# Two rotation tables instead of eight, a carried state turned between pairs of tiles, and q/k weights in two transfers

**Profiler page.** The page is one execution under the profiler, slowest core; times in us unless marked ns, Lnnn a source line. Parts: engine busy times, 40 slices in busy tenths (PEclk is TensorE's granted clock), DMA queues, the critical chain, the costliest instruction groups (busy, mean ns, idle before and its releaser), DMA issues.

```text
span 85.9 us, 2139 instructions; the slowest of 8 cores (80.6 to 85.9 us)
## 1 busy us (share of the span) xinstructions
PE 72.0 (84%) x798; PEld 58.0 (68%) x798; DVE 51.9 (60%) x147; ACT 44.2 (51%) x111; POOL 42.7 (50%) x70
## 2 busy tenths in 40 slices
PE   4995027899999984599999998999999999999520
PEld 4994015599988871499977867778786777765300
DVE  0005346874297443991034697766975699999670
ACT  4103001254733750346555697337699967679810
POOL 4006888058889540500006960474739961284570
PEclk9999975569999999858999999999999999999995
DMA  0600449836312199950000000000000102010133
GB/s 0 215 31 0 120 129 239 307 120 195 103 46 61 23 188 326 410 216 0 0 8 0 0 8 4 0 8 0 0 8 16 49 0 66 3 57 8 61 115 129
DMA packets 3834, 7.02 MB, mean 82 GB/s; under 512 B 624, under 2 KB 2032, under 8 KB 3824
## 3 DMA queue, kind: packets, MB, share of 16 engines
q1 hardware_dynamic: 3296, 5.32, 20.2%
q0 software_dynamic: 384, 1.05, 4.1%
q10 hardware_dynamic: 144, 0.52, 1.7%
HBM read 5.84 MB, written 1.05 MB: 80 GB/s over the span
## 4 chain that ended last, share of the span: by engine, by line
PE 46%; DMA 27%; POOL 9%; DVE 7%; issue 5%; ACT 2%; SPq 0%; POOLq 0%; DVEq 0%
DMA rot_sb<-in_rot_t 7%; DMA h<-in_table,ids_sb 7%; DMA wg_sb<-in_w_g 7%; DMA ids_sb<-in_ids 6%; PE bank_s L702 5%; PE bank_t L743 5%; PE bank_y L726 5%; PE bank_y L733 5%; PE bank_y L714 4%; PE bank_s L673 4%; PE bank_t L681 4%; POOL h L350 4%; PE bank_s L662 3%; DVE deq L569 2%; POOL qk_rot L376 2%
## 5 line engine op out<-in xcount | busy, mean ns | idle before, releaser
L381 POOL TENSOR_SCALAR_AFFINE_SELECT sT<-sT 128x768 f32<-128x768 f32 x8 | 7.0, 879 | 17.4 <-ACT sT L840 17.4
L376 POOL TENSOR_TENSOR qk_rot<-rot_cos,rot_sin 128x512 f32<-128x512 f32 x8 | 10.2, 1278 | 4.1 <-DVE rot_sin L503 4.1
L350 POOL DMA_INDIRECT h<-in_table,ids_sb x8 | 8.3, 1032 | 6.6 <-DMA ids_sb<-in_ids 5.1
L632 PE MATMUL bank_s<-ident,xhat 128*128 128x128 f32 x16 | 3.6, 314 | 6.8 <-DVE xhat L488 4.7
L840 ACT COPY sT<-bank_s 128x768 f32<-128x768 f32 x8 | 6.4, 800 | 4.3 <-PE bank_s L702 4.3
L826 ACT CAST xT_hi<-bank_s 128x256 fp32r<-128x256 f32 x8 | 3.0, 370 | 10.1 <-PE bank_s L632 10.1
L632 PEld LDWEIGHTS bank_s<-ident,xhat 128*128 128x128 f32 x16 | 2.2, 159 | 8.0 <-issue 5.0
L778 PE MATMUL bank_t<-zeros 128*128 128x128 f32 x40 | 6.6, 343 | 1.1 <-DVE zeros L577 1.1
L778 PEld LDWEIGHTS bank_t<-zeros 128*128 128x128 f32 x40 | 6.4, 256 | 1.1 <-DVE zeros L577 1.1
L400 POOL TENSOR_TENSOR h<-deq,h 128x256 f32<-128x256 f32 x7 | 5.1, 727 | 2.0 <-DVE deq L569 1.8
L821 ACT ACTIVATE xhat<-h,shift_sb,rstd_sb 128x256 f32<-128x256 f32 x6 | 3.6, 601 | 4.5 <-DVE shift_sb L481 4.5
(11 more groups left out here) (107 smaller groups left out, 200.7 us busy)
## 6 DMA issues: line engine op xcount, KB each, us to landing
rot_sb<-in_rot_t SPq DMA_DIRECT2D x8, 384.0 KB, 6.8
out<-h SPq DMA_DIRECT2D x8, 128.0 KB, 1.7
wqk_sb<-in_w_qk ACTq DMA_DIRECT2D x1, 512.0 KB, 5.4
wv_sb<-in_w_v SPq DMA_DIRECT2D x1, 256.0 KB, 3.6
wg_sb<-in_w_g SPq DMA_DIRECT2D x1, 256.0 KB, 5.6
wo_sb<-in_w_o SPq DMA_DIRECT2D x1, 256.0 KB, 6.8
rhs_sb<-in_rhs SPq DMA_DIRECT2D x1, 256.0 KB, 6.8
h<-in_table,ids_sb POOLq DMA_INDIRECT x8, 3.1
```

Of the source, the lines that this page charges most:

```text
L350: pool.indirect_dma_start(h0[:, t, 0:D], None, table, bass.IndirectOffsetOnAxis(ap=ids_sb[:, t:t + 1], axis=0))\
L376: nc.gpsimd.tensor_tensor(qk_rot[:, t % DEEP, :], rot_cos[:, t % RING, :], rot_sin[:, t % RING, :], ALU.add).then_inc(rot_added, 1)
L381: nc.gpsimd.affine_select(out=sT[:, t % RING, 0:ACT_BANKS, :, :], in_=sT[:, t % RING, 0:ACT_BANKS, :, :], compare_op=ALU.is_ge, fill=0.0, ...
L632: ins = pe.transpose(ps_xt[:, c, :], xhat[:, t % RING, c * P:c * P + P], ident[:, :])
```

**Timings so far.**

| what | value |
| --- | --- |
| time, median of 3 runs | 87.43 us (87.24 to 88.04) |
| the profiled execution: its time, its span | 87.67 us, 85.9 us |
| busy on the slowest core, 5: PE, DVE, ACT, POOL | 72.0, 51.9, 44.2, 42.7 us |
| TensorE's longest waits for data on core 5 | 4.7 us for the first normalised rows, 2.1 us for `xT_lo` at 33.2 us |
| the same wait for `xT_lo` on core 2 (span 80.7 us) | 0.5 us |
| VectorE's wait for a rotation table, core 5 | 2.7 us, once, at 31 us |
| DMA traffic | 7.02 MB, of it 3.0 MB rotation tables (8 transfers, median 6.8 us to landing) |
| queue of the q/k weights | 144 packets, 0.52 MB |

**Reference program.**

```python
h = concat(token_table[ids], category_table[ids])            # 8 x 1024 x 256
X = layernorm(h)
Q = xpos(X @ W_Q);  K = xpos(X @ W_K, downscale=True);  V = X @ W_V     # 8 heads of 32
# xpos at position n: pairs of columns turned by n*inv_freq, scaled by scale_vec ** (+-n/128)
Y = ((Q @ K.T) * D) @ V          # D[n,m] = gamma_h ** (n-m) for n >= m, else 0; no softmax
Yn = groupnorm_per_head(Y) * gn_weight + gn_bias
h = h + (silu(X @ W_G) * Yn) @ W_O
q, s = int8_per_row(layernorm(h));  r, t = int8_per_column(rhs)
h = h + (q @ r) * s * t
```

**Change tried.** Only the tables of positions 0 to 255 are kept: tiles 0, 2, 4, 6 use the first, tiles 1, 3, 5, 7 the second, so six of the eight transfers go (2.25 MB of 3.0). Positions then count from the start of a pair of tiles. The running sum is therefore brought into the next pair's frame by multiplying it with a 32 x 32 matrix per head: a new step `turn` on TensorE (8 small matmuls into `bank_t`) after tiles 1, 3 and 5, and `copy_turned` on ScalarE, whose result `recall` and `add_state` of tiles 2, 4 and 6 use. The matrices ride in `cols` (64 more columns). The q/k weights, one transfer of contiguous 4 KB per partition before, are two transfers, each of two 1 KB rows per partition. All orders but SyncE's are new.

```diff
+FRAME = 2
...
+        ps_turn = bank_t[:, D + 3 * HD:D + 3 * HD + HG * HD].rearrange("p (g d) -> p g d", d=HD)
...
-        rot_sb = sb("rot_sb", [P, TILES, 3 * D])
+        rot_sb = sb("rot_sb", [P, FRAME, 3 * D])
...
-        cols_sb = sb("cols_sb", [P, 2 * HG + P])
+        cols_sb = sb("cols_sb", [P, 2 * HG + P + HG * HD])
...
+        def state_before(t):
+            return state_turned[:, t, :, :] if t % FRAME == 0 else state_sum[:, t, :, :]
+
+        def after_state(after, t):
+            if t % FRAME == 0:
+                after(turned, t // FRAME)
+            else:
+                after(summed, t)
...
             load_rot(0)
             sp.dma_start(wg_sb[:, :, :], w_g).then_inc(loaded_g, 16)
-            sp.wait_ge(gathered[2], 16)
-            load_rot(1)
             sp.wait_ge(gathered[4], 16)
-            load_rot(2)
+            for t in range(1, FRAME):
+                load_rot(t)
             sp.dma_start(cols_sb[:, :], cols).then_inc(loaded_cols, 16)
             sp.wait_ge(gathered[7], 16)
-            load_rot(3)
             sp.dma_start(wo_sb[:, :, 0:D], w_o).then_inc(loaded_o, 16)
             sp.dma_start(rhs_sb[:, :, :], rhs).then_inc(loaded_rhs, 16)
-            for t in range(4, TILES):
-                load_rot(t)
...
             def rotate(t):
-                dve.wait_ge(loaded_rot[t], 16)
+                after(loaded_rot[t % FRAME], 16)
...
-                    dve.wait_ge(summed, t)
-                    nc.vector.tensor_tensor(state_sum[:, t + 1, :, :], ps_kv, state_sum[:, t, :, :], ALU.add)\
+                    after_state(after, t)
+                    nc.vector.tensor_tensor(state_sum[:, t + 1, :, :], ps_kv, state_before(t), ALU.add)\
...
             def bank_t_read():
                 after(rhs_fetched, issued["return_rhs"])
                 after(qk_copied, issued["transpose_qk"])
                 after(summed, issued["update"])
+                after(turned, issued["turn"])
...
+            def turn(t):
+                bank_t_read()
+                after(loaded_cols, 16)
+                after(summed, t + 1)
+                for g in range(HG):
+                    step = 2 * HG + P + g * HD
+                    for h in range(HPG):
+                        rows = slice(h * HD, h * HD + HD)
+                        ins = pe.matmul(ps_turn[rows, g, :], cols_sb[rows, step:step + HD], state_sum[rows, t + 1, g, :],
+                                        start=True, stop=True)
+                ins.then_inc(turn_done, 1)
...
             def high_of_qk(_):
-                act.wait_ge(loaded_qk, 16)
+                act.wait_ge(loaded_qk, 32)
...
+            def copy_turned(t):
+                act.wait_ge(turn_done, t // FRAME + 1)
+                nc.scalar.copy(state_turned[:, t + 1, :, :], ps_turn).then_inc(turned, 1)
...
-            act.dma_start(wqk_sb[:, :, :], w_qk).then_inc(loaded_qk, 16)
+            for m in range(2):
+                act.dma_start(wqk_sb[:, :, m * D:m * D + D], w_qk[:, :, m * D:m * D + D]).then_inc(loaded_qk, 16)
```

The new orders, where the turned state is made (TensorE, old above new):

```diff
-        return_rhs 0  gate_product 6  project_v 7  gate_product 7  project_qk_rest 5  update 1  scores 0
-        transpose_qk 2  project_qk 6  scores 1  retain 0  update 2  recall 1  transpose_qk 3  project_qk_rest 6
...
+        gate_product 6  project_v 7  gate_product 7  project_qk_rest 4  update 1  scores 0  turn 1  project_qk_rest 5
+        transpose_qk 2  project_qk 6  transpose_qk 3  project_qk_rest 6  scores 1  retain 0  recall 1  scores 2
...
+        project_qk_rest 7  variance 1  update 3  scores 4  turn 3  recall 2  recall 3  update 4  retain 2  update 5
+        retain 3  turn 5  variance 2  output 1  variance 3  scores 5  update 6  recall 4  transpose_qk 6  retain 4
```

More of the change, by code:

```diff
@@ L47 @@
     "tensor": """
[L48 to L52, removed]
@@ L53 @@
-        return_rhs 0  gate_product 6  project_v 7  gate_product 7  project_qk_rest 5  update 1  scores 0
-        transpose_qk 2  project_qk 6  scores 1  retain 0  update 2  recall 1  transpose_qk 3  project_qk_rest 6
-        variance 0  transpose_qk 4  retain 1  scores 2  transpose_qk 5  variance 1  project_qk 7  output 0  scores 3
-        recall 2  recall 3  update 3  retain 2  update 4  retain 3  update 5  scores 4  project_qk_rest 7  output 1
-        variance 2  variance 3  transpose_q 0  update 6  scores 5  transpose_qk 6  recall 4  recall 5  ffn 0
@@ L58 @@
[L58 to L61, removed]
+        transpose_x 0  project_qk 0  project_qk_rest 0  transpose_x 1  project_v 0  project_qk 1  project_v 1
@@ new lines @@
+        project_qk_rest 1  transpose_x 2  gate_product 0  project_qk 2  transpose_x 3  project_qk_rest 2  project_v 2
+        project_qk 3  gate_product 1  project_v 3  transpose_qk 0  transpose_x 4  gate_product 2  project_qk 4
+        transpose_x 5  update 0  project_qk_rest 3  gate_product 3  project_v 4  transpose_x 6  gate_product 4
+        transpose_qk 1  project_v 5  gate_product 5  transpose_x 7  project_qk 5  project_v 6  return_rhs 0
+        gate_product 6  project_v 7  gate_product 7  project_qk_rest 4  update 1  scores 0  turn 1  project_qk_rest 5
@@ new lines @@
+        transpose_qk 2  project_qk 6  transpose_qk 3  project_qk_rest 6  scores 1  retain 0  recall 1  scores 2
+        update 2  retain 1  transpose_qk 4  variance 0  scores 3  transpose_qk 5  project_qk 7  output 0
+        project_qk_rest 7  variance 1  update 3  scores 4  turn 3  recall 2  recall 3  update 4  retain 2  update 5
+        retain 3  turn 5  variance 2  output 1  variance 3  scores 5  update 6  recall 4  transpose_qk 6  retain 4
+        transpose_q 0  output 2  ffn 0  variance 4  transpose_q 1  output 3  scores 6  recall 5  recall 6  retain 5
@@ L62 @@
+        transpose_qk 7  ffn 1  variance 5  retain 6  scores 7  transpose_q 2  variance 6  output 4  recall 7
+        retain 7  output 5  ffn 2  variance 7  transpose_q 3  output 6  ffn 3  transpose_q 4  output 7  transpose_q 5
+        ffn 4  transpose_q 6  ffn 5  transpose_q 7  ffn 6  ffn 7""",
     "vector": """
         split_qk 0  stats1 0  aggregate1 0  stats1 1  aggregate1 1  normalise1 0  centre_v 0  split_low 0
-        normalise1 1  split_v 0  stats1 2  stats1 3  aggregate1 2  aggregate1 3  split_low 1  rotate 0  stats1 4
@@ L65 @@
[L65 to L74, removed]
@@ L75 @@
-        dequantise 3  row_scale 6  residual 7  row_inverse 6  row_maximum 7  row_scale 7  row_inverse 7  dequantise 4
-        dequantise 5  dequantise 6  dequantise 7  add_result 7""",
-    "scalar": """
[L78 to L89, removed]
@@ L90 @@
-    "gpsimd": """
[L91 to L97, removed]
+        normalise1 1  split_v 0  stats1 2  stats1 3  aggregate1 2  aggregate1 3  split_low 1  shift1 2  stats1 4
@@ new lines @@
+        stats1 5  aggregate1 4  rotate 0  aggregate1 5  split_low 2  rotate 1  stats1 6  split_low 3  shift1 3
+        stats1 7  split_low 4  aggregate1 6  aggregate1 7  split_low 5  shift1 4  rotate 2  add_state 0
+        quantise_rhs 0  split_low 6  split_low 7  rotate 3  add_state 1  centre_o 0  rotate 4  copy_masked 0
+        rotate 5  copy_masked 1  add_state 2  copy_masked 2  rotate 6  scale_y 0  gate_y 0  residual 0  copy_masked 3
+        row_maximum 0  add_state 3  scale_y 1  row_scale 0  gate_y 1  row_inverse 0  copy_masked 4  add_state 4
@@ new lines @@
+        add_state 5  rotate 7  residual 1  scale_y 2  add_state 6  copy_masked 5  gate_y 2  row_maximum 1
+        row_scale 1  scale_y 3  row_inverse 1  gate_y 3  residual 2  dequantise 0  scale_y 4  row_maximum 2
+        row_scale 2  residual 3  row_inverse 2  copy_masked 6  dequantise 1  scale_y 5  gate_y 4  gate_y 5
+        copy_masked 7  scale_y 6  residual 4  row_maximum 3  row_maximum 4  row_scale 3  row_scale 4  row_inverse 3
+        gate_y 6  row_inverse 4  residual 5  dequantise 2  row_maximum 5  scale_y 7  row_scale 5  gate_y 7
@@ new lines @@
+        residual 6  row_inverse 5  row_maximum 6  dequantise 3  row_scale 6  residual 7  row_inverse 6  row_maximum 7
+        row_scale 7  row_inverse 7  dequantise 4  dequantise 5  dequantise 6  dequantise 7  add_result 7""",
+    "scalar": """
+        high_of_qk 0  split_high 0  high_of_v 0  split_high 1  high_of_g 0  copy_v 0  normalise1 2  split_high 2
+        copy_v 1  normalise1 3  gate 0  split_high 3  copy_v 2  normalise1 4  gate 1  normalise1 5  split_high 4
+        gate 2  copy_qk 0  split_high 5  copy_v 3  normalise1 6  gate 3  split_high 6  copy_v 4  normalise1 7  gate 4
+        copy_v 5  copy_qk 1  rhs_rows 0  gate 5  split_high 7  copy_v 6  gate 6  fetch_rhs 0  copy_v 7  gate 7
+        copy_turned 1  copy_scores 0  copy_qk 2  copy_scores 1  square_y 0  copy_qk 3  copy_scores 2  copy_qk 4
+        rstd_y 0  square_y 1  copy_qk 5  copy_scores 3  rstd_y 1  copy_scores 4  copy_turned 3  sum_squares 0
+        square_y 2  copy_turned 5  rstd2 0  square_y 3  quantise 0  rstd_y 2  rstd_y 3  copy_qk 6  square_y 4
```

(60 more changed lines are left out.)

**Estimate beforehand.** The prediction took TensorE, fed late, to bound the kernel. It summed 87.4 - 3.8 (tables and clock) - 0.8 (start) + 0.9 (turns) = 83.7 us, lowered to 83.3 us for HBM relief, between 81.3 and 85.3 us.

**After the run.** Change in run time: -3.2%.

The kernel after takes 83.79 us (median of 4 runs, 83.69 to 83.93) against 87.34 us before (4 runs, 87.02 to 88.04): ratio 0.968, 95% interval 0.962 to 0.975.

The account below looks back on a forecast made before the run.

Parts of the forecast that it names:

- The table wait and the clock behind it are worth 3.8 us.: Middle of the slowest core: without the late rotation table, TensorE's 2.1 us wait and 1.7 us of slow clock go.
- The 1.7 us for the clock: Slowest core, behind TensorE's wait: 5 us at clock 0.66 would be about 1.7 us shorter at full clock.
- The start moves by 0.8 us.: Start: with 1 KB weight rows, ids and gathers come sooner until the weights' split bounds it; gain 0.8 us.
- Three turns cost 0.9 us.: Added turns: matmuls plus waits for VectorE and ScalarE, mostly covered by other steps; 0.3 us each, 0.9 us in all.
- Relief of HBM brings the ends together: All cores: less HBM load should bring their ends together, so 83.3 us was taken instead of 83.7 us.
- The strongest way to end slower: Turns: each locks `bank_t` through a round trip left open, 6.2 us lost, about 89.5 us; slower by over 1%: chance 0.02.

**Why the prediction was right, and where its terms were not.**

The forecast was 83.3 us, between 81.3 and 85.3, and the kernel takes 83.79 us against 87.34 us. The direction and the size were right; the split of the sum was not. Its two gains, 3.8 us for the tables and 0.8 us for the start, add up to the 4.5 us that both gave together only because one was too large and the other too small. The 0.9 us set aside for the turns came near the 0.8 us that the new orders lost. That the sum came out so well is luck.

**Main cause.** Two changes of the DMA traffic, of about equal weight (their intervals overlap), that end two kinds of lateness which strike some cores and spare others: late first rows, and a late rotation table. With both alone, under the old orders and without turning, the kernel took 82.97 us against 87.43 us. With six tables fewer alone it took 85.14 us, with the q/k weights in 1 KB rows alone 85.10 us. The slowest core sets the time: cores spread over 80.6 to 85.9 us before and over 81.1 to 82.0 us after.

**"The table wait and the clock behind it are worth 3.8 us."** The slowest core before had these waits, with a clock of 0.66 from 35 to 40 us behind them:

```profile
DVE rot_cos L502 <- DMA rot_sb<-in_rot_t: 2.7, 1, 2.7
PE bank_s L632 <- DVE xT_lo L493: 2.1, 1, 2.1
```

The mechanism is right: in the longest run of the kernel with 1 KB rows and eight tables, one core still shows TensorE waiting 2.6 us at 32 to 35 us and a clock of 0.66 in the five microseconds behind it, and both are gone without the tables. The step that failed is the size: it took one core's account for the kernel's. Taking away the table traffic alone gained 2.3 us, because other cores, late for another reason, then set the end (83.3 us of span on one that started at 12.6 us). The 1.7 us for the clock was that core's own too: core 3 before, where VectorE waited 2.1 us for a table and TensorE up to 1.5 us, kept a clock of 1.00 from 35 to 40 us.

**"The start moves by 0.8 us."** The forecast was that the ids, and the gathers with them, come sooner with the weights in 1 KB rows, until VectorE's split of the weights sets the start. That is right: the ids took 5.13 us on the slowest core before and 1.59 us on the slowest after, and VectorE now goes from the split of the weights to the first rows without a gap. But on two other late cores before (85.6 and 84.6 us of span) the ids took 3.5 and 3.6 us, against 3.3 us on a core of 81.3 us. The first tile's rows were there by 8.3 us, and the start waited 1.9 us for the second tile's rows, a wait that is gone too. The size was too small by two to three times: 2.3 us alone, and 1.6 us when taken out of the finished kernel. The forecast counted only the earlier instant. What makes up the rest is not shown. A candidate is the clock near the start, which stood at 0.66 from 10 to 20 us among the rows read and was not used: a core that began at 12.6 us had 0.58 and 0.74 in the two halves of that stretch, and over the eight cores it rose from 0.66 to 0.87 before to 0.83 to 1.00 after. Against it, two cores before that began at 10.5 and 10.6 us had 0.66 as well, and one of them ended at 81.3 us.

**"Three turns cost 0.9 us."** Not seen. Without them the kernel took 83.80 us (82.92 to 84.56), with them 83.79 us. In the trace TensorE idles 0.2 us before one of the three. The runs can't exclude some tenths.

**No term for the new orders.** They cost about 0.8 us: 82.97 us with the old orders and no turns, 83.80 us with the new ones and no turns. The intervals of the two ratios overlap (0.950 to 0.965 and 0.952 to 0.974), so this pair alone does not settle it; but six of seven runs with the old orders lie below every run of the whole change (82.65 to 83.56 us against 83.69 to 83.93 us), and the traces show a wait to go with it: 1.2 us on every core with the new orders and on none with the old ones, at the first `output` step, because the step that scales the first tile's rows, and ScalarE's table load of 1.28 us ahead of it, come later while TensorE's work ahead of `output` has run out. That this wait makes the whole 0.8 us was not tried alone.

**"Relief of HBM brings the ends together", 0.4 us.** The ends did come together (81.1 to 82.0 us), as they do with the two changes of the transfers alone (79.9 to 81.1 us). No run separates a third effect from those two.

**The strongest way to end slower**, that each turn locks its PSUM bank and stalls TensorE, was put at about 89.5 us and did not happen: on every core the next step's matmuls start 0.15 to 0.26 us after those of a turn, without idle time between.

**What to carry to other kernels.**

Where the metric is the slowest of several cores and the slow core changes from run to run, list for each core when it starts and where it waits before summing: a cause on one core is worth only the distance to the next core that is late for another reason, and causes that look small one by one can add up to the spread. Look at what a tiny transfer at the head of the chain shares its engines with; its time may be the neighbour's. When new orders come with a change, measure the change under the old ones too, as here they hid 0.8 us of its gain.

**What the runs showed of the hardware.**

A 4 KB load issued beside 512 KB of weights landed 2.6 to 5.1 us after its issue when the weights went in 4 KB rows (144 packets on their queue), and 1.6 to 2.5 us after it when they went in two transfers of 1 KB rows (544 packets), over all cores of the profiles. The weights' queue before and after:

```profile
q10 hardware_dynamic: 144, 0.52, 1.7%
q10 hardware_dynamic: 544, 0.52, 2.0%
```

Whether the shorter rows do it or the split into two transfers was not tried apart. The Trainium skill, page "DMA: Bandwidth & Descriptors", section "Queues, rings and completion order", says that a DMA engine changes from one queue to the next only between packets; the traces agree in direction, and no run here varies the packet itself.

The weights landed no sooner for it: their split by VectorE began at 5.4 to 7.4 us with 4 KB rows and at 6.9 to 7.7 us with 1 KB rows. That is later on the early cores, and more even.

The clock near the start depends on more than the start. Where TensorE idled 5.4 us before its first tile, the granted clock, which lies at 1.2 or 2.4 GHz, averaged 0.58 of full speed over 10 to 15 us and 0.74 over 15 to 20 us. Where it idled 2.5 us on core 5 after, the stretch from 10 to 20 us had 1.00. But five of the eight cores after had 0.83 there, one of them with an idle time of only 1.9 us, and core 0 of before started as early as 10.6 us and had 0.66, behind waits of 0.7 and 0.3 us between tiles. What decides it stays open.
